# Six attention programs of a two-layer transformer kernel joined into one planned program, and k's exponential kept in PSUM

## The diff under test

All 32 groups are described to one planner and run as one program without a block's end, a barrier or a clearing between batches. The order of groups becomes: four local groups of batch 0, then, for each next batch, its four local groups and the four causal ones of the batch behind, then the four causal ones of batch 3. Each step carries its batch, and waits for steps of other batches that it shares a buffer with (the source transfer waits for `h_turn` of the batch before, the x3_in transfer for `out1` of the next batch). The load semaphores go round a ring of three. The exponential of k (`k1_exp`) is written over its own PSUM bank, not to the `product` buffers of attention. The first, empty round of slot scatters is gone; batch 0 to 2 scatter their slots as soon as they are placed. Two estimates of the planner change.

```diff
-    LANDING = {"load": 9.0, "spread": 2.2, "source": 3.0, "x3_in": 3.0, ...}
+    LANDING = {"load": 4.5, "spread": 2.2, "source": 4.0, "x3_in": 3.0, ...}
...
-                "x2_turn": "x2_take", "k1": "k1_sum", "v1": "v1_sum", ...
+                "x2_turn": "x2_take", "k1": "k_feat", "v1": "v1_sum", ...
...
-    def __init__(self, windowed, fetched, route):
-        self.windowed, self.fetched = windowed, fetched
-        if route:
-            self.describe_route()
-        if windowed:
-            self.describe()
-        if any(windowed):
-            self.describe_layer()
+    def __init__(self, order):
+        self.batch, self.windowed = [b for b, w in order], [w for b, w in order]
+        self.describe()
+        for b in range(B):
+            self.describe_layer(b)
+        for b in range(B):
+            self.describe_route(b)
...
-        if fetched:
-            add(("source",), "SP", 6.0)
+        for b in range(1, B):
+            add(("source", b), "SP", 6.0, ("h_turn", 1, NC - 1, b - 1))
             for y in range(2):
                 for c in range(NC):
-                    add(("fetch", y, c), "PE", 0.45, ("source",))
-                    add(("refill", y, c), "ACT", 0.6, ("fetch", y, c))
+                    add(("fetch", y, c, b), "PE", 0.45, ("source", b), ("out1", 3, b - 1))
+                    add(("refill", y, c, b), "ACT", 0.6, ("fetch", y, c, b))
...
-                        add(("load", g, a, slot, y), "SP", 0.46 if y is not None else 0.64, (kind, g // 2, q), last)
+                        add(("load", g, a, slot, y), "SP", 0.55 if y is not None else 1.05, (kind, g // 2, q), last)
...
-            if n in (2, 4) and n + 2 < groups:
+            if n and n % 2 == 0 and n + 2 < groups:
                 prep(n // 2 + 1)
...
-        add(("x3_in",), "SP", 3.0)
+        add(("x3_in", b), "SP", 3.0, ("x3_out", b), self.known("out1", 3, b + 1), self.known("x4_out", b - 1),
+            self.known("z_out", b - 1))
...
-        for k in range(TOPK):
-            for t in range(NT):
-                add(("scatter", k, t), "POOL", 1.05)
+        if b < B - 1:
+            for k in range(TOPK):
+                for t in range(NT):
+                    add(("scatter", k, t, b), "POOL", 1.05, ("place", b))
...
-                add(("k1_exp", k), "ACT", 0.55, ("k1_sum", k), ("k_feat", k - 2) if k >= 2 else None,
-                    ("add", self.groups // 2 - 1, NT - 1))
+                add(("k1_exp", k), "ACT", 0.55, ("k1_sum", k))
...
-            eng.wait_ge(loaded[g], 16 * 2 * SLOTS)
+            eng.wait_ge(loaded[g % RING], 16 * 2 * SLOTS * (g // RING + (g % RING > 0)))
...
-                        ins = act.activation(u.kexp[k % 2], u.kfeat[:, half(k)], ACT.Exp, bias=u.minus[:, :])
+                        ins = act.activation(bank_of("k1", k, b), u.kfeat[:, half(k)], ACT.Exp, bias=u.minus[:, :])
...
-                        ins = dve.scalar_tensor_tensor(u.kfeat[:, half(k)], u.kexp[k % 2], 1.0, u.kfeat[:, half(k)],
+                        ins = dve.scalar_tensor_tensor(u.kfeat[:, half(k)], bank_of("k1", k, b), 1.0, u.kfeat[:, half(k)],
...
+ORDER = tuple([(0, True)] * NG + [x for b in range(B - 1) for x in [(b + 1, True)] * NG + [(b, False)] * NG] +
+              [(B - 1, False)] * NG)
...
-            near, far = (True,) * NG, (False,) * (NG // 2)
-            attend(near, 0, later=later)
-            attend(far + near + far, 1)
-            with nc.Fori(1, B - 1) as b:
-                attend(far + near + far, b + 1, b - 1)
-            attend(far + far, None, B - 2)
-            attend((), None, B - 1)
+            attend_and_pass_on(nc, u, rounds, a["x"], later, slots_gathered, slots_dram, z_dram, x4_dram)
```

More of the change, by code:

```diff
@@ L69, in semaphores @@
     return named(dict(made, all=[h for n, h in made.items() if not n.endswith("_gathered")]))
[L72 to L83, removed]
 def dve_chain(dve, sem):
@@ L108 @@
 class Planner:
-    LANDING = {"load": 9.0, "spread": 2.2, "source": 3.0, "x3_in": 3.0, "x3_out": 3.0, "x4_out": 3.0, "z_out": 3.0}
+    LANDING = {"load": 4.5, "spread": 2.2, "source": 4.0, "x3_in": 3.0, "x3_out": 3.0, "x4_out": 3.0, "z_out": 3.0}
     def begin(self):
@@ L218 @@
                 "o_turn": "o_take", "pj": "y1", "x1_turn": "x1_take", "r": "r_low", "k0": "relu", "v0": "gated",
-                "x2_turn": "x2_take", "k1": "k1_sum", "v1": "v1_sum", "q1": "q_feat", "kv": "kv_mask", "m": "m_take",
+                "x2_turn": "x2_take", "k1": "k_feat", "v1": "v1_sum", "q1": "q_feat", "kv": "kv_mask", "m": "m_take",
                 "a": "a_take", "out1": "y3", "h_turn": "h_take"}
-    def __init__(self, windowed, fetched, route):
-        self.windowed, self.fetched = windowed, fetched
-        self.groups = len(windowed)
+    def __init__(self, order):
+        self.batch, self.windowed = [b for b, w in order], [w for b, w in order]
+        self.groups = len(order)
         self.units = [(g, h) for g in range(self.groups) for h in range(2)]
-        self.of_kind = {True: [g for g in range(self.groups) if windowed[g]],
-                        False: [g for g in range(self.groups) if not windowed[g]]}
+        self.of_kind = {x: [g for g in range(self.groups) if order[g] == x] for x in dict.fromkeys(order)}
         self.begin()
-        if route:
-            self.describe_route()
-        if windowed:
-            self.describe()
-        if any(windowed):
-            self.describe_layer()
+        self.describe()
[3 more added lines that the diff above has]
+            self.describe_route(b)
         self.arrange()
@@ L240, in place_of, with group_of, projected, last_projected @@
     def place_of(self, g):
-        return self.of_kind[self.windowed[g]].index(g)
+        return self.of_kind[self.batch[g], self.windowed[g]].index(g)
+    def group_of(self, b, windowed, place):
+        return self.of_kind[b, windowed][place]
+    def projected(self, b, windowed):
+        return NT * (self.group_of(b, windowed, NG - 1) // 2 + 1)
+    def last_projected(self, b, windowed):
+        return ("proj", self.group_of(b, windowed, NG - 1) // 2, NT - 1)
     def count_shared(self):
@@ L286, in describe @@
         self.cells = [(g, h, t) for g, h in units for t, a, e in self.query_cells(g, h)]
-        fetched = self.fetched and (("refill", 1, NC - 1),) or ()
-        if fetched:
-            add(("source",), "SP", 6.0)
+        for b in range(1, B):
+            add(("source", b), "SP", 6.0, ("h_turn", 1, NC - 1, b - 1))
             for y in range(2):
                 for c in range(NC):
-                    add(("fetch", y, c), "PE", 0.45, ("source",))
-                    add(("refill", y, c), "ACT", 0.6, ("fetch", y, c))
+                    add(("fetch", y, c, b), "PE", 0.45, ("source", b), ("out1", 3, b - 1))
+                    add(("refill", y, c, b), "ACT", 0.6, ("fetch", y, c, b))
         def prep(j):
+            b = self.batch[2 * j]
+            rows = (("refill", 1, NC - 1, b) if b else None) if windowed[2 * j] else ("h_take", 1, NC - 1, b)
             for t in range(NT):
                 n = NT * j + t
-                add(("proj", j, t), "PE", 0.66, *(fetched if windowed[2 * j] else ()),
+                add(("proj", j, t), "PE", 0.66, rows,
                     name("load", 2 * j - 1, 1, 5, None) if t == 0 else None,
@@ L366, in softmax @@
             add(("out", g, h), "PE", 0.45, ("collect", g, h),
-                *([name("x4_out")] if windowed[g] else [name("z_out"), name("z_turn", 1, 1), name("x4", 3)]))
+                *([] if self.place_of(g) else [self.known("x4_out", self.batch[g] - 2)] if windowed[g] else
+                  [self.known(*x, self.batch[g] - 1) for x in (("z_out",), ("z_turn", 1, 1), ("x4", 3))]))
             add(("divide", g, h), "DVE", 0.75, ("out", g, h))
             if windowed[g] and self.place_of(g) == 1:
-                add(("back", g - 1, h), "PE", 0.45, ("divide", g, h), ("proj", self.of_kind[True][-1] // 2, NT - 1))
+                add(("back", g - 1, h), "PE", 0.45, ("divide", g, h), self.last_projected(self.batch[g], True))
                 add(("keep", g - 1, h), "ACT", 0.6, ("back", g - 1, h))
@@ L380, in describe, with known, describe_norm @@
                     softmax(n - 1, h)
-            if n in (2, 4) and n + 2 < groups:
+            if n and n % 2 == 0 and n + 2 < groups:
                 prep(n // 2 + 1)
-    def describe_norm(self, name, after, applied):
+    def known(self, *x):
+        return x if 0 <= x[-1] < B else None
+    def describe_norm(self, b, name, after, applied):
         for h in range(2):
-            self.add((name + "_var", h), "DVE", 0.8, (after, 2 * h + 1))
-            self.add((name + "_root", h), "ACT", 0.5, (name + "_var", h))
-            self.add((name + "_scale", h), "DVE", 1.1, (name + "_root", h))
+            self.add((name + "_var", h, b), "DVE", 0.8, (after, 2 * h + 1, b))
+            self.add((name + "_root", h, b), "ACT", 0.5, (name + "_var", h, b))
```

(135 more changed lines are left out.)

268 lines of the change are left out of this document (132 added, 136 removed).

## The program it belongs to

```python
# layer 0: attention in a window of 64 keys, with rotary positions, then a gated channel mix
q, k, v = split(x @ w_qkv.T);  q, k = rotary(q), rotary(k)
allowed = (j <= i) & (i - j < 64)
x = norm(x + (softmax(where(allowed, q @ k.T * scale, -inf)) @ v) @ w_out.T)
xr, xk = mu_r * x + (1 - mu_r) * x_prev, mu_k * x + (1 - mu_k) * x_prev
x = norm(x + sigmoid(xr @ W_r.T) * (square(relu(xk @ W_k.T)) @ W_v.T))
# layer 1: linear attention, causal attention over all earlier keys, a mixture of 8 experts
q, k, v = elu(x @ Wq + bq) + 1, elu(x @ Wk + bk) + 1, x @ Wv + bv
x = norm(x + (q @ F) @ ((k @ F).T @ v) @ Wo + bo)          # F: random_features, by head
h = norm(x) * ln1_g + ln1_b
x = x + softmax(causal(rope(h @ Wq1) @ rope(h @ Wk1).T)) @ (h @ Wv1) @ Wproj
h2 = norm(x) * ln2_g + ln2_b
gates = softmax(h2 @ Wgate);  top 2 of 8 experts, 1024 slots for each expert
x = norm(x + sum of gate * expert(h2))
```

## The kernel as it stood

| what | value |
|---|---|
| time, median of three | 2199.84 us (2196.07 to 2201.97) |
| the profiled execution's own time | 2197.95 us |
| its span | 2196.2 us |
| PE busy | 1874.8 us (85%), 11092 instructions |
| DVE busy | 1030.1 us (47%) |
| ACT busy | 900.9 us (41%) |
| POOL busy | 684.8 us (31%) |
| mean granted TensorE clock | 0.917 |

### Profiler output for the unedited kernel

How to read it: one execution, slowest core, us unless ns; L and a number is a source line. 1 busy time by engine, 2 the same in 40 slices (tenths; PEclk the granted TensorE clock), 3 DMA queues, 4 the chain that set the end, 5 groups by cost and what they waited for, 6 DMA issues and landing times. The chain is left out here.

```text
span 2196.2 us, 33587 instructions
## 1 busy us (share of the span) xinstructions
PE 1874.8 (85%) x11092; PEld 1115.5 (51%) x11092; DVE 1030.1 (47%) x2379; ACT 900.9 (41%) x1855; POOL 684.8 (31%) x991
## 2 busy tenths in 40 slices
PE   4998699899889989996998999699844999999990
PEld 2566345555443655554355555433332666666660
DVE  2456465487375547745744784576430000000014
ACT  1453255446527443662554465347511222222212
POOL 4203234213253320326232132532144233333220
PEclk8999799999979999997999999889956999999995
DMA  5600305520141543005044400423032233333215
GB/s 162 83 2 1 91 7 76 74 29 1 41 96 29 64 64 41 2 21 112 26 59 60 59 1 1 92 56 48 2 105 89 70 75 77 77 68 65 43 17 163
DMA packets 96381, 123.47 MB, mean 56 GB/s; under 512 B 15328, under 2 KB 69536, under 8 KB 96048
## 3 DMA queue, kind: packets, MB, share of 16 engines
q1 hardware_dynamic: 81360, 104.39, 23.8%
q0 software_dynamic: 14848, 16.85, 4.7%
HBM read 44.85 MB, written 25.58 MB: 32 GB/s over the span
## 5 line engine op out<-in xcount | busy, mean ns | idle before, releaser
L948 ACT ACTIVATE b_probs<-b_psum 128x512 f32<-128x512 f32 (+3 forms) x896 | 430.6, 538 | 266.2 <-PE b_psum L821 255.9
L1187 DVE TENSOR_REDUCE b_mneg<-b_psum 128x2 f32<-128x384 f32 (+5 forms) x608 | 337.8, 593 | 150.3 <-PE b_psum L805 144.8
L805 PE MATMUL b_psum<-b_qk 96*128 96x192 bf16 (+4 forms) x1280 | 325.9, 325 | 10.9 <-DVE b_mhalf L1187 5.6
L821 PE MATMUL b_psum<-b_qk 99*128 99x512 bf16 (+5 forms) x1344 | 295.0, 295 | 12.1 <-ACT b_probs L948 6.7
L836 PE MATMUL b_psum<-b_probs,b_v 128*32 128x512 f32 (+5 forms) x2688 | 234.3, 424 | 1.4 <-issue 1.3
L1552 DVE TENSOR_TENSOR b_ye<-b_psum,b_b2b 128x512 f32<-128x512 f32 x32 | 22.1, 692 | 429.1 <-PE b_psum L1507 423.6
L1507 PE MATMUL b_psum<-b_w,b_hid 128*128 128x256 f32 x1024 | 222.4, 379 | 0.8 <-ACT b_hid L1531 0.8
L1498 PE MATMUL b_psum<-b_xgt,b_w 128*128 128x512 f32 x512 | 222.2, 594 | 0.0
L1531 ACT ACTIVATE b_hid<-b_psum,b_b 128x512 f32<-128x512 f32 x128 | 88.0, 688 | 318.3 <-PE b_psum L1498 317.6
L1507 PEld LDWEIGHTS b_psum<-b_w,b_hid 128*128 128x128 f32 x1024 | 193.9, 190 | 27.6 <-ACT b_hid L1531 1.6
L821 PEld LDWEIGHTS b_psum<-b_qk 99*128 99x128 bf16 x1344 | 125.2, 100 | 145.4 <-ACT b_probs L948 72.7
(11 more groups left out here) (212 smaller groups left out, 2611.5 us busy)
## 6 DMA issues: line engine op xcount, KB each, us to landing
b_qk<-b_split SPq DMA_DIRECT2D x324, 128.0 KB, 5.8
b_w<-in_W SPq DMA_DIRECT2D x16, 1024.0 KB
b_qk<-b_split SPq DMA_DIRECT2D x120, 64.0 KB, 2.6
b_src<-in_x SPq DMA_DIRECT2D x4, 1024.0 KB, 5.7
before_last_norm<-b_early SPq DMA_DIRECT2D x4, 1024.0 KB, 4.5
b_o<-before_last_norm SPq DMA_DIRECT2D x4, 1024.0 KB
before_last_norm<-b_o SPq DMA_DIRECT2D x4, 1024.0 KB
normed<-b_y SPq DMA_DIRECT2D x4, 1024.0 KB, 4.5
```

The costliest lines, as they stand in the source:

```text
L805: ins = pe.matmul(out[:, i, :], q[0:KS, h, P * t:P * t + P], q[0:KS, HG + h, a:e], start=not last, stop=True, skip_group_check=True)
L821: ins = pe.matmul(out[:, i, :], q[0:KM, HG + h, P * t:P * t + P], q[0:KM, h, a:e], start=not windowed[g], stop=True, skip_group_check=True)
L948: act.activation(probs_of((g, h2, t))[:, heads[0]:heads[-1] + 1, a - BANK * h2:e - BANK * h2], bank, ACT.Exp, scale=SCALE).then_inc(s.exp_ ...
L1187: dve.tensor_reduce(out, in_bank(("max",) + x[1:], heads, e - a), AX.X, ALU.max, negate=True).then_inc(s.max_read, 1)
```

## Forecast, written ahead of the run

PE was taken as the busiest engine up to about 1640 us, drained at each end. Three full ends (90 us) and two at 10 us make 110; less 15 to 20 gives -95: 2105 us, range 2060 to 2145.

## On the chip

The edit saved 5.4% of the run time.

The new kernel takes 2078.27 us (median of four, 2074.86 to 2081.84), against 2197.95 us before in the same comparison: a ratio of 0.9455, interval 0.9431 to 0.9478, so about 120 us less.

A forecast was written before the change was run, and what follows sets the result against it.

The forecast's parts named there:

- The term of the ends: Five ends of programs up to about 1640 us: 110 us counted, 15 to 20 come back, sum -95 us.
- a full end: Ends near 590, 985 and 1385 us: PE idle time and cold start at lower clock, about 30 us each.
- three windows of 20 us: At the end near 985 us: PE idle 12.3, 7.8 and 1.4 us, 4.0 and 6.5 lost by clock, 32 in all.
- the three other ends: One further end with about 30 us counted, and those near 250 and 1590 us with 10 us each.
- The deduction for VectorE: VectorE, busy 18.99 of 20 us in the ramp, only has work moved: 15 to 20 of 110 us come back.
- the place near 250 us: End near 250 us: stays exposed in large part, as the second batch needs the first one's layer chain; counted 10 us.
- only as a risk: One long plan runs by estimates; in-order queues, SyncE above all, stall behind late steps; could give 2215 us; slower 0.08.
- the balance gets worse: Local groups in one stretch, four causal in the next: worse balance; with queue stalls could give 2215 us; slower 0.08.

## Review

### Why the prediction was right in its time and wrong in its split

The forecast was 2105 us, 2060 to 2145; the kernel takes 2078.27 us, against 2197.95 before. The direction and the range held, but the reasons given carry less than half of the measured gain.

- **The measured cause.** Three parts add up to the 120 us. Taking away only the ends of programs, with the old order of groups and the old estimates of the planner, took the time from 2198.87 to 2148.92 us: 50 us. Adding the new estimates of the load transfers gave 2106.07 us: 43 more. Adding the new order of the groups gave 2078.27 us: the last 28. The ends are about two fifths of the gain and the estimates over a third, and the two are nearly independent: the estimates alone, put in the kernel before with all its ends, gave 48 us (2150.38 us).
- **The term of the ends was mis-sized.** The prediction priced a full end at about 30 us, from PE's idle time and slow clock in three windows of 20 us, and came to 95 us for five ends. The ends alone gave 50. From one batch's transfer of x3 (its rows after the linear attention) to that of the next, a stretch with one full end in it, taking out the end gave 15 us (393.3 to 378.6) and 11 us (392.8 to 382.0). That leaves 24 us for the three other ends together, where 50 were counted. Only the first of the three windows is the drain: PE was idle there for 12.3 us and lost 2.0 by the clock, near what an end gave. The two others begin 20 us later, after a window in which PE was busy for 19.75 of 20 us at the full clock, and in them VectorE was busy for 16.64 and 18.99 of 20 us. Most of that loss came back: with the end gone, the same place still had 6.7 us of idle time and 6.0 us of loss by the clock, behind a VectorE busy for 19.12 of 20 us. The deduction for VectorE was the right thought, but it was taken once, 15 to 20 us, and not at each of three places: 13 us at each are 39. Right was that the place near 250 us, counted at 10, stays exposed: from 220 to 280 us PE was idle for 20.9 us before and for 20.8 with the ends alone gone. In the new kernel it is 28.0, with 15.9 in one piece that ends at 267.90 us, for the first loads of the second batch.
- **What an end costs.** A second clearing block at each of the six ends took 34 us more, 5.7 us each. If the six blocks that the change takes out cost the same, which is an estimate from that run, they are about 34 of the 50 us, and drain and cold start together only some 16.
- **The estimates were left out of the sum.** The prediction named the planner's estimates only as a risk, and gave no term to their change. They were worth 43 to 48 us with the old order and 37 with the new. The main numbers changed are what a 128 KB load costs the queue, 1.05 us and not 0.64, and when it lands, after 4.5 us and not 9.0. The row that shows why was in the trace of the kernel before: PE waited 34.9 us in 12 waits for a 12 KB transfer of maxima, issued behind up to fourteen 128 KB loads on the same queue. The longest was 7.52 us, after an issue at 777.56 us that released PE at 785.98. With the new estimates alone this wait fell to 3.0 us in 4 waits, 32 us less beside a gain of 48. In the new kernel the old estimates raised it from 10.3 to 37.3 us, 27 us more beside a loss of 37.
- **The order has two signs.** The prediction held it for a risk ("the balance gets worse") with a time of 2215 us. With the ends kept, the new order alone is indeed slower, 2237.13 us: each program then begins with four local groups, and in the 80 us around an end PE was idle for 27.1 us, before for 21.8. With the ends gone it is 28 us faster (34 with the old estimates). The windows show where, as far as a trace can: while one batch's layer steps finish on a full VectorE, PE has local groups that don't need them, and it worked 19.19 of 20 us there at a clock of 1.00, not 14.20 at 0.74. Most of the 28 us is clock: PE's idle time fell by only 5.0 us, and its busy time by 22.1.
- **Two misses that offset each other.** The ends gave 45 us less than counted, estimates and order 71 us more. That the time fell inside the range is in good part luck, and no proof of the sum.
- **What stays open.** K's exponential in PSUM and the missing first round of scatters were not tried by themselves; they are part of the 50 us of the ends. The trace bounds the first one's instructions: sixteen ACT exponentials at 687 ns, before 723, and sixteen VectorE steps at 687 ns, before 748, 1.6 us in all. What freeing the `product` buffers is worth to the schedule was not measured. GpSimd, which issues the scatters, is busy for 16.3 us less (668.5, before 684.8), and it is busy for only a third of the span. The planner's cost of the routing's logits also went from 1.3 to 1.8 us, and was not set back in any kernel without ends. New estimates and new order with the ends kept were not tried together.

About half of the gain is the clock: in the stretch of attention PE's idle time fell by 62.8 us and its busy time by 53.9 us for the same matmuls, at a mean granted clock of 0.95 and not 0.91. In the Trainium skill, "TensorE: Matmul & The Clock Gate", section "Part 1: The HAM clock gate", TensorE falls from 2.4 to 1.2 GHz when it has idled. The windows agree: one of the kernel before behind an end had PE idle for 7.8 us and stood at 0.67, the ones of the new kernel with 0.8 us idle at 1.00. Idle time within the same window does not tell the clock by itself, however: in the next window of the kernel before PE was idle for 1.4 us only and stood at 0.65.

### What to carry to other kernels

When a schedule is laid out from estimates, read the waits on small urgent transfers first: if they were issued behind a burst of large ones on the same queue, the estimate of the large ones may be too low. New estimates of the transfers were here worth about as much (48 us) as taking out every end (50 us). Of the loss at a barrier, count as gain only what no full engine will hold back again at the same place, and take that off for each place. Try an order of work again once the barriers are gone: the one that was 41 us slower with them was 28 us faster without.

### What the runs showed that was not expected

- A barrier block that only clears the semaphores cost 5.7 us (34 us for six), about as much as the landing of the 1 MB source transfer (5.7 us).
- Idle time and clock are separate gains. The whole change took 62.8 us of idle time and 53.9 us of busy time from PE for the same matmuls, but the parts differ. From 60 us to the first gather, with only the estimates new, with only the ends gone, and with both but the old order:

```profile
60.00:1624.80 1564.80, 1387.98 (x9315) 793.32 (x9313) 943.13 (x2111) 763.66 (x1639) 495.48 (x833) 0.92 0.26 48
60.00:1619.10 1559.10, 1375.63 (x9308) 789.46 (x9306) 938.52 (x2108) 767.59 (x1639) 479.54 (x815) 0.93 0.29 48
60.00:1578.30 1518.30, 1357.23 (x9307) 784.54 (x9305) 936.52 (x2108) 761.39 (x1639) 478.36 (x817) 0.94 0.29 49
```

Against the kernel before (218.9 us idle, 1389.0 busy) the estimates alone took 42.1 us of idle time and only 1.0 of busy time; the ends alone 35.4 and 13.4; the new order, put on top of both, 5.0 and 22.1.

- Measured at one place, a 12 KB transfer took 8.4 us from its issue to the instruction that it released when fourteen 128 KB loads had been issued just before it.
